# Two-layer transformer on eight cores: per-engine job orders, eleven staging slots, and the gather and first scores placed among the value products

## The chip, the cores and the metric

One Trainium2 chip, eight cores, one launch. Each core runs the same program on its own data, with no traffic between cores. The time is in device microseconds, that of the slowest core. TensorE (PE), VectorE (DVE), ScalarE (ACT), GpSimd (POOL) and SyncE (SP, here only the queue of transfers) each run their own stream of instructions and meet by semaphores.

## What is computed

A batch of 4 sequences of 256 tokens of width 512 goes through two layers; each is `x + attention(norm(x)) * silu(ffn(norm(x)))`:

```python
xn = _layernorm(x, axis=-1)
s = _L0_attn_ref(xn, L0_attn_wq, L0_attn_wk, L0_attn_wv, L0_attn_wo)        # 32 heads of 16, causal
g = _silu(_L0_ffn_ref(xn, L0_ffn_gate_w, L0_ffn_gate_b, L0_ffn_expert_w, L0_ffn_expert_b))  # 8 experts, argmax
x = x + s * g
xn = _layernorm(x, axis=-1)
s = _L1_attn_ref(xn, L1_attn_w_qkv, L1_attn_b_qkv, L1_attn_w_dense, L1_attn_b_dense)  # 8 key heads, bias
g = _silu(_L1_ffn_ref(xn, L1_ffn_router_w, L1_ffn_A, L1_ffn_B))             # top 2 of 4 LoRA experts
x = x + s * g
```

Both attentions rotate q and k by position. The softmax of layer 0 is over scores with no further mask than the causal one; in layer 0 each token takes the one expert with the largest gate.

## The kernel before

A core has one sequence and one half of its tokens for the output: layer 0 is computed for all 256 tokens (two tiles of 128: tile 0, tile 1), layer 1 only for the 128 queries of tile 1, with keys and values of both tiles. Products are made of float16 pairs: each factor is split into a high and a low part, and three products (hi·hi, lo·hi, hi·lo) are added in PSUM, so a projection is 12 matmuls (three times four chunks of 128) of up to 512 columns (`product`, L1137). Only layer 0's q projection is taken from the staged float32 weights (`whole_product`, L1148).

Weights arrive as float32 in 32 pieces of up to 1024 columns (512 KB), which SP loads into six staging slots in turn, each once the piece six places ahead has been used up. ACT makes a piece's high part (`split`, L516), then DVE its low part (L715), counted by the semaphores `w_hi` and `w_lo`. The order of the pieces: q (two, used as they are), the small weights (gate, router, LoRA A), k (two), v (two), biases, 16 for the experts, `o0` two, `kv1` one, `q1` two, `o1` two, `w_b`. The constants (cosines, the index row, the identity matrix) come in one transfer after x and ahead of the pieces.

`build` writes one block per engine, and all call `program`: a list of jobs `start`, then `run0` (layer 0's attention in 8 groups of four heads, and beside group k the product of one expert), a list `between`, `run1` (layer 1's attention, 8 groups) and `end`. `start` and `between` are one list for all engines; an engine runs those jobs in which it has a part, in that order. The jobs of the start: `norm0` (statistics L719, `rstd` by POOL's `pow` L460, `xn` L733), `turn` (transposes L1350, ACT L528, DVE L858), `keep_warm` (products of ones that nothing reads, L1124), `natural` (float16 parts of the normed x for the gather, ACT L569, DVE L863), `proj` (a projection, with its rotation on ACT L542 and DVE L895), `stack` (high part ACT L563, a second copy ACT L565, low part POOL L476), `small` (gate logits), `choose` (argmax, DVE L740 to L762), `ranks` (where in the sorted order each token goes: PE L1385, DVE L769 to L778), and then, inside `run0`, `sel`, `gather` (tokens in expert order, L1400), `chosen` (transposes for the way back). `run0` on PE turns a group's queries and keys (L1170, L1188), makes scores (L1209 to L1221) whose row maxima DVE takes (L1006), turns queries with their maxima (ACT `qmT` L629), makes the transposed scores (L1236 to L1251), which ACT exponentiates twice (L640 float16, L648 float32), with POOL's low part L484; then values (L1278 to L1282), outputs on DVE (L1016, L1024), the chunk's turn (L1297), and the expert product (L1157), combined on DVE (L935).

The transition holds out0 (attention output product), y (the combined experts), gate, weigh, resid, the norm of layer 1, turns, projections with bias (L1162), `queries` and `keys` (copies that lay out q and k for layer 1), and `choose` of layer 1 (DVE L740 to L804, which ends in `r_bias` L800; ACT's `r_exp` L590). `high` is ACT's part of a split alone. `beside1` names what runs beside the groups of layer 1: `keys` and `queries` of what is left, `gates` and the weight splits beside the last two groups. `out1` is the last product; its first three matmuls (chunks in which aT is there) lie inside the last groups.

The same job's PSUM bank comes from its place in the list (`banked`).

## Time and profile before

| | |
|---|---|
| median of 3 runs | 182.71 us (182.56 to 182.96) |
| profiled execution | 182.21 us |
| span of its slowest core (4) | 180.5 us |
| spans of all cores | 177.4 to 180.5 us |
| mean granted clock of TensorE | 0.779 to 0.792 |

The page gives busy times of the engines and slices of the span; the chain of waits tells what was released by what. A timeline has one line for an instruction or a run of like ones: start in us, duration, engine, line, operation, tiles, and in brackets the idle time before it and what released it. For matmuls the durations of a run overlap a little. `PEclk` in a windows view is the granted clock, 1.0 being the full 2.4 GHz.

### The profile page before, as it was taken

The page shows a single profiled execution, that of the slowest core. Times are in us where ns is not written, and L with a number is a line of the kernel's source. Part 1 is how long each engine was busy: PE and PEld are TensorE (multiplying, and loading weights), DVE is VectorE, ACT ScalarE, POOL GpSimd, SP SyncE. Part 2 cuts the span into 40 slices and gives each one's busy share as a digit, 9 for nine tenths or more (in the row PEclk, how much of TensorE's full clock was granted, in tenths as well). Part 3 has the DMA queues.
Part 4 walks back from the last instruction along what each step waited for, and adds up shares of the span by engine and source line. Part 5 has one row for each costly group of instructions (what it writes and reads, how often), then busy time and mean ns, then how long its engine had stood idle before and what let it go on. Part 6 is the DMA issues. An engine that isn't in the chain of part 4 may idle for free.

```text
span 180.5 us, 3396 instructions; the slowest of 8 cores (177.4 to 180.5 us)
## 1 busy us (share of the span) xinstructions
PE 150.4 (83%) x1273; PEld 84.7 (47%) x1273; DVE 120.7 (67%) x248; ACT 108.9 (60%) x155; POOL 57.1 (32%) x56
## 2 busy tenths in 40 slices
PE   3799689797999996998898899966997787875770
PEld 1354234374556572755465355322665365642420
DVE  3768682469797885768496555979448945469523
ACT  3096836669889879497767813415247587765010
POOL 7500602220155161524426124011112076777000
PEclk9999857888888888888888888888588888886555
DMA  4991899600747453343616410000000000000001
GB/s 129 254 310 63 228 253 311 200 3 19 216 117 174 143 152 121 115 124 108 182 54 212 164 36 4 0 0 0 0 0 5 0 0 4 0 4 2 0 2 62
DMA packets 5201, 17.01 MB, mean 94 GB/s; under 512 B 576, under 2 KB 832, under 8 KB 5184
## 3 DMA queue, kind: packets, MB, share of 16 engines
q1 hardware_dynamic: 5184, 16.78, 31.0%
q8 instruction: 11, 0.18, 0.4%
q14 instruction: 6, 0.05, 0.1%
HBM read 16.52 MB, written 0.26 MB: 93 GB/s over the span
## 4 chain that ended last, share of the span: by engine, by line
PE 68%; DVE 14%; ACT 7%; issue 5%; DMA 3%; SPq 0%; POOL 0%; DVEq 0%
PE psBW L1157 13%; PE psS L1137 9%; PE psO L1137 5%; PE psBW L1137 4%; DMA const<-in_const 3%; PE psS L1221 3%; ACT p_his L640 3%; PE psT L1170 2%; DVE w_o L715 2%; PE psBW L1251 2%; PE psBW L1239 2%; PE psBW L1247 2%; PE psBW L1148 2%; PE psO L1282 2%; PE psO L1280 2%
## 5 line engine op out<-in xcount | busy, mean ns | idle before, releaser
L1157 PE MATMUL psBW<-w_all,xs 128*128 128x512 f16 x96 | 26.6, 436 | 3.8 <-DVE aT L1039 3.8
L484 POOL TENSOR_TENSOR p_lo<-p,p_his 128x1536 f16<-128x1536 f32 (+1 forms) x7 | 18.8, 2688 | 32.9 <-ACT p L648 32.9
L1006 DVE TENSOR_REDUCE qs<-psS 128x2 f16<-128x512 f32 (+1 forms) x40 | 26.2, 691 | 3.7 <-PE psS L1221 2.6
L715 DVE SCALAR_TENSOR_TENSOR w_all<-slots,w_all 128x1024 f16<-128x1024 f32 x20 | 25.2, 1260 | 2.4 <-ACT w_all L516 2.4
L516 ACT ACTIVATE w_all<-slots 128x1024 f16<-128x1024 f32 x20 | 21.1, 1056 | 0.7 <-DMA slots<-in_w_qkv 0.7
L648 ACT ACTIVATE p<-psBW 128x1536 f32<-128x1536 f32 (+1 forms) x16 | 19.7, 1234 | 0.0
L640 ACT ACTIVATE p_his<-psBW 128x1536 f16<-128x1536 f32 (+1 forms) x14 | 17.7, 1266 | 2.7 <-PE psBW L1251 2.2
L1157 PEld LDWEIGHTS psBW<-w_all,xs 128*128 (+1 forms) x96 | 10.1, 108 | 18.0 <-issue 17.9
L484 POOL TENSOR_TENSOR w_o<-p,p_his 128x1536 f16<-128x1536 f32 (+1 forms) x4 | 11.0, 2741 | 17.6 <-ACT p L648 17.6
L935 DVE SCALAR_TENSOR_TENSOR ffn<-psBW,mine,ffn 128x512 f32 (+1 forms) x8 | 6.0, 751 | 14.5 <-PE psBW L1157 14.5
L1137 PE MATMUL psS<-w_o,aT 128*128 128x512 f16 x36 | 12.4, 492 | 1.2 <-DVE aT L1039 1.2
L629 ACT ACTIVATE qmT<-psT 128x512 f16<-128x512 f16 (+1 forms) x16 | 7.8, 490 | 8.1 <-PE psT L1170 8.1
L1278 PEld LDWEIGHTS psO<-vs,p_his 128*128 128x128 f16 x144 | 11.8, 99 | 1.8 <-issue 1.8
L1278 PE MATMUL psO<-vs,p_his 128*128 128x17 f16 x144 | 12.6, 173 | 0.0
L1280 PEld LDWEIGHTS psO<-vs,p_his 128*128 128x128 f16 x144 | 11.5, 98 | 1.8 <-issue 1.8
L1280 PE MATMUL psO<-vs,p_his 128*128 128x16 f16 x144 | 12.3, 171 | 0.0
L1219 PE MATMUL psS<-mask_qk,identb 128*128 128x256 bf16 x32 | 9.7, 303 | 1.3 <-issue 0.9
L476 POOL TENSOR_TENSOR qs<-p,qs 128x512 f16<-128x512 f32 (+1 forms) x4 | 4.2, 1044 | 20.2 <-ACT qs L563 20.2
L1170 PE MATMUL psT<-ident,qs 128*128 128x128 f16 x80 | 9.3, 237 | 1.4 <-DVE qs L1006 1.0
L1016 DVE RECIPROCAL recip<-psO 128x8 f32<-128x8 f32 (+1 forms) x16 | 3.1, 193 | 9.0 <-PE psO L1282 9.0
L1170 PEld LDWEIGHTS psT<-ident,qs 128*128 128x128 f16 x80 | 6.1, 105 | 6.4 <-issue 2.8
L1124 PE MATMUL psO<-ones 128*128 128x512 f16 x15 | 5.6, 540 | 2.8 <-DVE ones L1106 2.8
(240 smaller groups left out, 346.8 us busy)
## 6 DMA issues: line engine op xcount, KB each, us to landing
slots<-in_w_exp SPq DMA_DIRECT2D x16, 512.0 KB, 4.6
slots<-in_w_qkv SPq DMA_DIRECT2D x6, 512.0 KB, 8.4
slots<-in_w_o SPq DMA_DIRECT2D x4, 512.0 KB, 4.2
slots<-in_w_q SPq DMA_DIRECT2D x2, 512.0 KB, 4.1
x<-in_x SPq DMA_DIRECT2D x2, 256.0 KB, 3.6
slots<-in_w_kv SPq DMA_DIRECT2D x1, 512.0 KB, 4.0
slots<-in_bias SPq DMA_DIRECT2D x1, 256.0 KB, 5.1
slots<-in_w_b SPq DMA_DIRECT2D x1, 256.0 KB, 4.1
```

The source lines that it names most:

```text
L484: pool.tensor_tensor(low_place(x)[:, 0:w], exact_place(x)[:, 0:w], high_place(x)[:, 0:w], ALU.subtract).then_inc(s["p_lo"], 1)
L516: act.activation(dst[:, 0], src, ACT.Copy, scale=WS).then_inc(s["w_hi"], 1)
L640: act.activation(high_place(x), src, ACT.Exp, scale=scale).then_inc(s["p_hi"], 1)
L648: act.activation(exact_place(x), src, ACT.Exp, scale=scale).then_inc(s["p32"], 1)
L715: dve.scalar_tensor_tensor(out=dst[:, 1], in0=src, scalar=WS, in1=dst[:, 0], op0=ALU.mult, op1=ALU.subtract).then_inc(s["w_lo"], 1)
L1006: dve.tensor_reduce(out, src, AX.X, ALU.max, negate=True).then_inc(s["s_max"], 1)
L1137: last_ = pe.matmul(out, lhs[:, i, c, at], w[:, j, c, lo:lo + out.shape[1]], start=start and (c, i, j) == steps[0], stop=(c, i, j) == step ...
L1157: last_ = pe.matmul(out, xs[i][c][:, at], w[:, j, c, :], start=(c, i, j) == steps[0], stop=(c, i, j) == steps[-1])
L1170: last = pe.transpose(tT[:, at:at + P], q[:, t, h:h + 2, :].rearrange("p h k -> p (h k)"), ident16[:])
L1219: pe.matmul(bank[:, :, P:SEQ], identb[:], mask_qk[:].unsqueeze(1).broadcast_to([P, 2, P]), start=True, stop=False, skip_group_check=True)
L1278: pe.matmul(o_ps[:, i, h, :], high_place(x)[:, at:at + P], vs[l][:, kt, v, 0:HD + 1], start=kt == 0, stop=False, skip_group_check=True)
L1280: pe.matmul(o_ps[:, i, h, 0:HD], high_place(x)[:, at:at + P], vs[l][:, kt, v, HD + 1:VW], start=False, stop=False, skip_group_check=True)
```

## The change

Each engine gets its own list for the start and for the transition (`start_pe`, `start_act`, `start_dve`, `start_pool`, `between_pe` and so on), with PSUM banks named per job; the engines no longer share an order. Besides the new order there are these edits:

- Five more staging slots lie in the space of `w_o0` and `w_qkv1`, which is free until late; pieces 6 to 10 go there with no wait. The constants follow the two q pieces and no longer hold the identity, which POOL builds.
- On DVE the `ones` memset is first, the identity's casts are next, and the norm is tile 0 whole, then tile 1 whole.
- `natural`'s high part goes from ACT to POOL; layer 0's second copies in `stack` from ACT to DVE (job `again`).
- The gathered `xs` lies in a part of `w_o1`, not over `xT`; so `sel`, both gathers and the first turn and scores can stand between or ahead of the value products; `chosen` goes behind the first transposed scores, and POOL's low part of group 0 waits for it.
- The warming matmuls: 12 to 10, 3 to 2, and 6 to 4.
- Splits: `kv1` and the first piece of `q1` come ahead of the last expert's combination on DVE, the second ahead of the last chunk; ACT likewise. Both pieces of `o1` are split on DVE beside group 6 of layer 1 (before: one in the transition), ACT's second and that of `w_b` in the transition, and `out1` waits for both.
- `choose` of layer 1 goes from the transition to beside group 2.
- PE's transition: out0's rest of tile 1, y of tile 0, out0 of tile 0 and its rest (before: out0 of tile 0 first).

```diff
-        xT_at = nc.sbuf_base - 2 * CH * SEQ * 2
-
-        xs = [[nc.alloc_sbuf_tensor_at(f"xs{i}{c}", [P, SEQ], F16, offset=xT_at + 2 * SEQ * (CH * i + c)) for c in range(CH)] for i in range(2)]
+        xs_at = w_o1_at + 2 * 3 * 512
+        xs = [[nc.alloc_sbuf_tensor_at(f"xs{i}{c}", [P, SEQ], F16, offset=xs_at + 2 * SEQ * (CH * i + c)) for c in range(CH)] for i in range(2)]
...
+        def slot_no(i):
+
+            return i if i < SLOTS + EXTRA else (i - SLOTS - EXTRA) % SLOTS
+
+        def piece_ahead(i):
+
+            return i - SLOTS - EXTRA if i < 2 * SLOTS + EXTRA else i - SLOTS
+
+        def slot_at(n):
+            if n < SLOTS:
+                return slots[:, n, :]
+            half, n = (late[0], n - SLOTS) if n < SLOTS + 2 else (late[1], n - SLOTS - 2)
+            return half[:, SLOT * n:SLOT * (n + 1)]
+
...
+        start_dve = [("turn", 0, 0), ("flags",), ("turn", 0, 1), ("natural",), ("weights", 4), ("proj", 0, 0, 0), ("weights", 5), ("proj", 0, 1, 0), ("small", 0), ("choose", 0),
+                     ("weights", 7), ("proj", 0, 0, 1), ("ranks",), ("again", 0, 0), ("again", 1, 0), ("proj", 0, 1, 1), ("again", 0, 1), ("again", 1, 1), ("proj", 0, 0, 2), ("weights", 8)]
...
+        beside1 = {0: [(6, "keys", 1), (0, "queries", 1)], 2: [(0, "choose", 1)], GROUPS - 2: [(0, "gates"), (0, "weights", until["o1"])], GROUPS - 1: [(0, "weights", N)],
+                   GROUPS: [(3, "mid"), (1, "delta")]}
...
-            sp.dma_start(const[:], a["const"]).then_inc(s["const"], 16)
             for i in range(N):
-                if SLOTS <= i < SLOTS + WHOLE:
-
-                    sp.wait_ge(s["proj0"], TILES)
-                elif i >= SLOTS:
-
-                    sp.wait_ge(s["w_lo"], halves(i - SLOTS + 1))
+                if i == WHOLE:
+                    sp.dma_start(const[:], a["const"]).then_inc(s["const"], 16)
+                if i >= SLOTS + EXTRA:
+                    if piece_ahead(i) < WHOLE:
+
+                        sp.wait_ge(s["proj0"], TILES)
+                    else:
+
+                        sp.wait_ge(s["w_lo"], halves(piece_ahead(i) + 1))
...
+            pool.memset(ident32, 1.0).then_inc(s["ident"], 1)
             pool.memset(minus_half[:], -0.5).then_inc(s["masks"], 1)
+            pool.wait_ge(s["ident"], 1)
+            pool.affine_select(out=ident32, in_=ident32, compare_op=ALU.is_ge, fill=0.0, base=0,
+                               pattern=[[-1, P]], channel_multiplier=1).then_inc(s["ident"], 1)
+            pool.wait_ge(s["ident"], 2)
+            pool.affine_select(out=ident32, in_=ident32, compare_op=ALU.is_ge, fill=0.0, base=0,
+                               pattern=[[1, P]], channel_multiplier=-1).then_inc(s["ident"], 1)
...
-                split(until["kv1"])
+                split(until["q1"])
                 job(0, "split_y", 1)
                 chunk_hi(these[GROUPS - 1])
-                split(until["q1"])
...
+                split(until["q1"] - 1)
                 job(7, "expert", EXPERTS)
                 job(0, "split_y", 1)
                 outputs(these[GROUPS - 1])
+                split(until["q1"])
                 chunk_lo(these[GROUPS - 1])
-                split(until["q1"] - 1)
...
+            dve.memset(ones[:], XS).then_inc(s["ones"], 1)
             for i in range(2):
                 dve.memset(kT[i][BLK:P, :, 0, :], 0.0)
                 dve.memset(kT[i][0:BLK, :, 1, :], 0.0)
             for l in range(2):
                 dve.memset(vs[l][:, :, :, HD:HD + 1], 1.0)
             dve.memset(logits[1][:, :, LORA:8], NEG)
-            dve.memset(ones[:], XS).then_inc(s["ones"], 1)
+
+            dve.wait_ge(s["ident"], 3)
+            dve.tensor_copy(ident16[:], ident32)
+            dve.tensor_copy(identb[:], ident32).then_inc(s["made"], 1)
 
             for t in range(TILES):
                 dve.wait_ge(s[f"x_in{t}"], 16)
                 norm_stats(0, t)
                 norm_var(0, t, t + 1, t + 1)
-
-            dve.wait_ge(s["const"], 16)
-            dve.tensor_copy(ident16[:], ident32)
-            dve.tensor_copy(identb[:], ident32).then_inc(s["made"], 1)
-            program(job, run0, run1)
+                norm_x(0, t)
+            program(job, start_dve, run0, between_dve, run1)
...
+                    pe.wait_ge(s["w_lo"], halves(until["o1"]))
                     pe.wait_ge(s["at_lo1"], hi // 3)
...
-                turn_qk(these[0])
-                for x in banked(lead, (2,)):
-                    job(*x)
+                job(2, "sel")
+                job(3, "gather", 0)
+                job(5, "gather", 1)
                 pe.wait_ge(s["first"], 1)
                 loaded.append(pe.value_load(first[0:1, 0:1], min_val=1, max_val=EXPERTS))
+                turn_qk(these[0])
+                job(6, "proj", 0, 1, 2, hi=STEPS // 2)
                 scores(these[0], 0, 2)
                 turn_qk(these[1])
-                job(6, "chosen")
+                job(6, "proj", 0, 1, 2, lo=STEPS // 2)
                 scores(these[0], 2, 3)
```

What this makes of the order on three engines follows. Names: `ones` is the operand of the warming matmuls, `stats`, `mv`, `var_eps` and `xn` are the norm's, a semaphore `s_x_in0` is a tile of x that has landed, `s_rstd0` POOL's root.

DVE at the start of the program, before:
```order
L1106 MEMSET ones 128x128
L719 BN_STATS stats<-x 128x6 [waits s_x_in0]
L725 BN_AGGR mv<-stats 128x2 [waits s_bn0]
L728 TENSOR_SCALAR var_eps<-mv 128x1 [waits s_mv0]
L719 BN_STATS stats<-x 128x6 [waits s_x_in1]
L725 BN_AGGR mv<-stats 128x2 [waits s_bn0]
L728 TENSOR_SCALAR var_eps<-mv 128x1 [waits s_mv0]
L1114 CAST ident<-const 128x128 [waits s_const]
L1115 CAST identb<-const 128x128
L733 TENSOR_SCALAR xn<-x,mv,rstd 128x512 [waits s_rstd0] x2
```

and in the changed kernel:
```order
L1147 CAST ident<-ident 128x128 [waits s_ident]
L1148 CAST identb<-ident 128x128
L748 BN_STATS stats<-x 128x6 [waits s_x_in0]
L754 BN_AGGR mv<-stats 128x2 [waits s_bn0]
L757 TENSOR_SCALAR var_eps<-mv 128x1 [waits s_mv0]
L762 TENSOR_SCALAR xn<-x,mv,rstd 128x512 [waits s_rstd0]
L748 BN_STATS stats<-x 128x6 [waits s_x_in1]
L754 BN_AGGR mv<-stats 128x2 [waits s_bn0]
L757 TENSOR_SCALAR var_eps<-mv 128x1 [waits s_mv0]
L762 TENSOR_SCALAR xn<-x,mv,rstd 128x512 [waits s_rstd0]
```

The casts went from behind both tiles' statistics to ahead of them and read the new identity, and `xn` of tile 0 now stands ahead of tile 1's statistics.

PE from the last value product to the load of the first loop bound, before (`p_lo` holds the permutation, `ffn` the normed x for the gather):
```order
L1137 MATMUL psS<-w_all,xT 128x512 [waits s_w_lo,s_rope0]
L1137 MATMUL psS<-w_all,xT 128x512 x11
L1170 MATMUL psT<-ident,qs 128x128 [waits s_cleared0,s_flags,s_qk_again0,s_qk_lo0]
L1170 MATMUL psT<-ident,qs 128x128 x3
L1188 MATMUL psT<-ident,ks 128x128 x4
L1405 MATMUL psS<-chosen,p_lo 128x8 [waits s_v_lo0]
L1405 MATMUL psS<-chosen,p_lo 128x8 x3
L1400 MATMUL psBW<-p_lo,ffn 128x256 [waits s_perm,s_nat_hi,s_rope0,s_logits0]
L1400 MATMUL psBW<-p_lo,ffn 128x256 x7
L1400 MATMUL psBW<-p_lo,ffn 128x256 [waits s_perm,s_nat_lo,s_v_lo0,s_rope0]
L1400 MATMUL psBW<-p_lo,ffn 128x256 x7
L1504 TENSOR_LOAD first [waits s_first]
```

and in the changed kernel, behind the first value product:
```order
L1449 MATMUL psS<-chosen,p_lo 128x8 [waits s_perm]
L1449 MATMUL psS<-chosen,p_lo 128x8 x3
L1444 MATMUL psBW<-p_lo,ffn 128x256 [waits s_perm,s_nat_hi,s_rope0,s_logits0]
L1444 MATMUL psBW<-p_lo,ffn 128x256 x7
L1444 MATMUL psBW<-p_lo,ffn 128x256 [waits s_perm,s_nat_lo,s_xt_lo0,s_rope0]
L1444 MATMUL psBW<-p_lo,ffn 128x256 x7
L1549 TENSOR_LOAD first [waits s_first]
L1549 ISA x2
L1209 MATMUL psT<-ident,qs 128x128 [waits s_cleared0,s_flags,s_qk_again0,s_qk_lo0]
L1209 MATMUL psT<-ident,qs 128x128 x3
L1227 MATMUL psT<-ident,ks 128x128 x4
L1176 MATMUL psO<-w_all,xT 128x512 [waits s_w_lo,s_rope0]
```

`sel` (L1449), the gathers (L1444) and the load moved ahead of the first turn, and the second value product (`psO<-w_all,xT`) comes behind that turn, in two halves.

ACT at the beginning of layer 1 (`qmT` are turned queries, `p_his` and `kT` the softmax's float16 place, `p` its float32 one), before:
```order
L563 ACTIVATE qs<-p 128x16x16 [waits s_rope1]
L565 ACTIVATE qs<-p 128x16x16
L590 ACTIVATE r_exp<-logits,r_bias 128x4 [waits s_r_bias]
L606 ACTIVATE w_all<-psO 64x4x256 [waits s_off_diag,s_keys1]
L629 ACTIVATE qmT<-psT 128x2x128 [waits s_t2]
L640 ACTIVATE p_his<-psBW 128x1024 [waits s_pv,s_st]
L629 ACTIVATE qmT<-psT 128x2x128 [waits s_t2]
```

and in the changed kernel, three groups later:
```order
L677 ACTIVATE p<-psBW 128x1024 [waits s_p_lo_rest,s_p_lo]
L669 ACTIVATE p_his<-psBW 128x1024 [waits s_pv,s_st]
L658 ACTIVATE qmT<-psT 128x2x128 [waits s_t2]
L677 ACTIVATE p<-psBW 128x1024 [waits s_p_lo_rest,s_p_lo]
L619 ACTIVATE r_exp<-logits,r_bias 128x4 [waits s_r_bias]
L669 ACTIVATE kT<-psBW 128x1024 [waits s_pv,s_st]
L658 ACTIVATE qmT<-psT 128x2x128 [waits s_t2]
```

`r_exp`, which waits for `r_bias`, moved from ahead of the second `keys` copy to ahead of group 2's softmax.

## Rows read from the trace of the kernel before

**Rows 1.** The list of cores: span, mean granted clock.

```profile
core 4: 180.5 us, clock 0.789
```

**Rows 2.** Timeline of PE at the start, core 4.

```profile
2.82 4.77 PE L1124 MATMUL psO<-ones 128*128 128x512 f16 x12 [2.82 <-DVE ones L1106]
...
23.43 0.19 PE L1385 MATMUL psS<-below,ones 128*128 128x8 f16 x2 [2.32 <-issue]
...
23.66 4.62 PE L1137 MATMUL psO<-w_all,xT 128*128 128x512 f16 x12
28.11 3.32 PE L1137 MATMUL psBW<-w_all,xT 128*128 128x512 f16 x12
...
36.02 0.26 PE L1405 MATMUL psS<-chosen,p_lo 128*128 128x8 f16 x4 [0.92 <-DVE vs L923]
...
42.30 0.44 PE L1170 MATMUL psT<-ident,qs 128*128 128x128 f16 x4 [1.03 <-DVE qs L1006]
```

**Rows 3.** Windows, core 4: stretch, us, PE busy (instructions), PEclk, DMA share, GB/s.

```profile
25.00:26.00 1.00, 1.00 (x4) 0.50 1.07 315
126.00:128.00 2.00, 2.00 (x13) 0.56 0.00 0
```

**Rows 4.** Timeline of PE in the transition, core 4.

```profile
121.20 0.75 PE L1350 MATMUL psBW<-const,xn 128*128 128x128 f32 x4 [1.80 <-DVE xn L733]
...
125.28 0.43 PE L1162 MATMUL psO<-bias,ones 1*128 1x256 f16 x2 [1.76 <-DVE w_qkv L715]
125.64 2.30 PE L1137 MATMUL psO<-w_qkv,xT 128*128 128x256 f16 x12
...
131.50 1.75 PE L1137 MATMUL psS<-w_qkv,xT 128*128 128x256 f16 x12
```

**Rows 5.** The same window of PE on core 0.

```profile
126.00:128.00 2.00, 2.00 (x16) 0.81 0.00 0
```

**Rows 6.** Timeline of DVE before group 0's softmax, core 4.

```profile
35.27 0.69 DVE L923 SCALAR_TENSOR_TENSOR vs<-psS,vs 128x512 f16<-128x512 f32 x1 [2.28 <-ACT vs L547]
...
41.56 0.68 DVE L1006 TENSOR_REDUCE qs<-psS 128x2 f16<-128x512 f32 x1
```

**Rows 7.** Timeline of POOL and DVE at the norm, core 4.

```profile
5.43 0.55 POOL L460 TENSOR_TENSOR rstd<-var_eps,minus_half 128x1 f32<-128x1 f32 x1 [0.76 <-DVE var_eps L728]
...
7.28 0.33 DVE L1114 CAST ident<-const 128x128 f16<-128x128 f32 x1 [0.93 <-DMA const<-in_const]
...
7.60 1.25 DVE L733 TENSOR_SCALAR xn<-x,mv,rstd 128x512 f32<-128x512 f32 x2
```

**Rows 8.** Timeline of PE at the first turn, core 6.

```profile
8.37 0.63 PE L1350 MATMUL psBW<-const,xn 128*128 128x128 f32 x4 [1.50 <-DVE xn L733]
```

**Rows 9.** The page's groups: count | busy, mean ns | idle before.

```profile
L715 DVE SCALAR_TENSOR_TENSOR w_all<-slots,w_all 128x1024 f16<-128x1024 f32 x20 | 25.2, 1260 | 2.4 <-ACT w_all L516 2.4
```

**Rows 10.** Timeline of DVE, ACT in layer 1's first groups, core 4.

```profile
137.98 0.17 DVE L740 MAX8 top<-logits 128x8 f32<-128x8 f32 x1
...
148.35 0.18 DVE L1016 RECIPROCAL recip<-psO 128x4 f32<-128x4 f32 x1 [1.33 <-PE psO L1282]
...
139.11 0.30 ACT L590 ACTIVATE r_exp<-logits,r_bias 128x4 f32<-128x4 f32 x1 [0.56 <-DVE r_bias L800]
...
147.69 1.02 ACT L640 ACTIVATE kT<-psBW 128x1024 f16<-128x1024 f32 x1
149.21 0.38 ACT L629 ACTIVATE qmT<-psT 128x256 f16<-128x256 f16 x1 [0.50 <-PE psT L1170]
```

**Rows 11.** Timeline of PE, DVE, POOL at the tail, core 4.

```profile
163.57 1.23 PE L1137 MATMUL psS<-w_o,aT 128*128 128x512 f16 x3
167.93 0.45 PE L1297 MATMUL psT<-const,attn 128*128 128x128 f32 x1 [3.12 <-DVE attn L1024]
...
165.24 2.19 DVE L715 SCALAR_TENSOR_TENSOR w_o<-slots,w_o 128x1024 f16<-128x1024 f32 x1
...
165.19 1.16 POOL L484 TENSOR_TENSOR kT<-p,p_his 128x512 f16<-128x512 f32 x1
```

143 lines of the change are left out of this document (78 added, 65 removed).

## Prediction, made before the changed kernel was run

> **What bounds the kernel now.** I read the list of cores first: the slowest, core 4, spans 180.5 us, and the executions' time is set by it [rows 1]. Then TensorE's (PE's) row in the slices of the page: it is nearly full wherever the loops run, so what can be won is PE's own idle time and what PE loses to its clock. Then PE's timeline from the start to expert 0, and over the transition between the layers. Two places stand out. After the k product of tile 0 PE waits 2.32 us for the expert choice (`ranks`, L1385), and the 12 matmuls behind that wait take 4.62 us, where the next 12 of the same form take 3.32 [rows 2]: the granted clock was 0.50 there, which is the lower of its two levels, 1.2 GHz of 2.4 [rows 3]. In the transition PE waits 1.80 us for tile 1's norm and, after six warming matmuls, 1.76 us for a split of `w_qkv` on VectorE (DVE) [rows 4]. There too the clock falls on core 4, to 0.56 in 126 to 128 us [rows 3]. On core 0 it was granted 0.81 in the same stretch [rows 5], so this loss differs from core to core. The loops between, over 8 head groups each, keep their order, and I count them as a shift.
>
> **The start: what goes.** The new PE order puts both k products' work around `ranks` so that the choice chain on DVE has 12 matmuls of tile 0's k product (3.32 us) as cover before PE asks for it; the weights of that product no longer come behind the bias piece but in slots of their own. The wait of 2.32 goes: **-2.3**. With it goes the low clock behind it: 4.62 - 3.32 = 1.30, **-1.3** [rows 2]. Behind the value products PE waited 0.92 for the value's low part and 1.03 for maxima, and 0.3 for another maximum between them, 2.2 together [rows 2]. In the new order `sel`, both gathers and the first turn lie ahead of the second half of the v product, so the 0.92 is covered. But DVE now takes tile 1's low value part (0.69) ahead of the third maximum of group 0 (0.68) [rows 6], and ScalarE's (ACT's) high part comes before both, for about as long again. Of these 2.0 us PE has 0.3 us of work beside, so 1.7 of new idle time stands against 2.2 of old: **-0.5**.
>
> **The start: what comes.** GpSimd (POOL) now builds the identity, one memset and two selects of 128x128, ahead of its first `pow`. The trace shows no such select. Below, the cost is nothing, since POOL was idle for 0.76 us before its first `pow`; above, it is two of the 0.55 us that the tiny `pow` took [rows 7], 1.1. And `norm_x` of tile 0 now stands on DVE ahead of tile 1's statistics, so tile 1's chain (statistics, `pow` 0.55, `norm_x` half of 1.25) is serial. DVE waited 0.93 for the constants and then cast the identity (0.33) ahead of both `norm_x` [rows 7]; that goes, a gain of up to 0.9. I take **+0.3**, between -0.9 and +1.1, since tile 1's `pow` is 0.55 on a chain that is now serial. The work that the start adds elsewhere is hidden: the value pieces in five more slots are loads with no wait; the four second copies on DVE, each at most the 0.68 of an instruction of that width [rows 6], are asked for by the turn that PE reaches only after both gathers; ACT gets this time back. The start together: -2.3 - 1.3 - 0.5 + 0.3 = **-3.8**.
>
> **The clock at the start** is the largest unknown. PE has 10 warming matmuls from about 1.1 us (the `ones` memset is now DVE's first), 4.77 us for 12 before [rows 2], so they end near 5.4. Tile 0's turn comes near 7.1 and is short; tile 1's waits for its own `norm_x`, near 9.0; two warming matmuls follow. That is 1.7 us of idle time, 0.5 of work and 1.8 of idle time ahead of the 7 us of whole q products. Before, core 6 had 1.50 us of idle time there with no fall behind it [rows 8]; 2.32 us was followed by a fall, and so were 1.80 and 1.76 with 1.75 of work between them [rows 2, 4]. The new pattern is nearest to that last one, shorter work between two idle times of the same size. If the clock falls, one fall cost 1.3 in the 12 matmuls of [rows 2], where part of it also fell on idle time and on tiny matmuls; had all of the 4.62 us run at half speed, it would be 2.3. Between these I take **+1.7** for one stretch; the clock low through both q products is about +3.5; held, it is 0. I take one stretch.
>
> **The transition.** The `w_qkv` split for which PE waited 1.76 us (L1162 behind DVE L715 [rows 4]) is now done before the last expert is mixed, in the idle time of DVE. **-1.8**. The products behind it ran at the lower clock: the first 12 matmuls took 2.30 and the third 12 took 1.75 [rows 4]; with the turn and the second product between them (0.3 and 0.2) that is 1.05. Without the second idle time I take the clock as held: **-1.0**. What is late next is tile 0's norm on DVE, which lies beside tile 1's product. The splits that moved ahead cost DVE 1.26 us each [rows 9]; they delay `split_y` and the last chunk by some 1.2 us, and y's products of tile 1 by as much. PE has out0's rest of tile 1 and y(0) ahead of them, so I count it at nothing; if that cover fails it is +1.2. Together **-2.8**.
>
> **Choice of layer 1.** It leaves DVE's path ahead of the first maxima, where it took 1.13 us up to `r_bias` [rows 10]. ACT however now has the last split of `w_o1` and that of `w_b` (half as wide) ahead of the second `keys` copy; with each no longer than DVE's 1.26 [rows 9] they can hold up to 1.9 us of it, and PE's first scores of layer 1 wait for that copy. So between -1.1 and +0.8, and I take **-0.4**. Its new place is a wait: in group 2 of layer 1 ACT's `r_exp` (was L590) stands **ahead of** group 2's softmax and waits for `r_bias`, which DVE computes behind the outputs of group 0. Before, DVE took 1.13 us from the first MAX to `r_bias` (137.98 to 139.11), the outputs of group 0 began at 148.35, so MAX can start at 148.75 and `r_exp` at 149.9, ending about 150.1. But the softmax of group 2 began at 147.69 and the next `qmT` copy on ACT at 149.21 [rows 10]. The softmax thus ends at 151.1; queued behind it on ACT are `qmT` of group 3 and the exact exponentials, and PE's transposed scores wait for `qmT`. From 149.21 to 151.05: **+1.8**. For less: PE is not far from its limit in these rounds, so a part may be caught up; the bounds are 0 and 2.4 (the whole of 147.69 to 150.1).
>
> **The tail.** Both `w_o1` pieces are now split together at the last group but one, and `out1` waits for all of them, where PE before did three matmuls of it (1.23 us) ahead of that split and inside a wait of 3.12 [rows 11]. One split took 2.19 beside POOL's subtraction of 1.16 [rows 11], the second takes the undisturbed mean of 1.26 [rows 9], 1.1 of it behind the end of the first. It ends near 168.5 in place of 167.4; then PE does the three matmuls, and the turn of the chunk comes at 169.85 in place of 167.93: **+1.9**. Its bounds are +1.1 and +2.4.
>
> **The sum.** -3.8 - 2.8 - 0.4 + 1.8 + 1.9 = -3.3, with the clock held at the start. The profiled execution took 182.21 us (its span 180.5, with 1.7 around it), 0.5 less than the median of 182.71. By its own time the sum gives 178.9; carried to the median, **179.4**. With one stretch of low clock at the start, +1.7: **181.1**. That is my forecast.
>
> **A rule of the Trainium skill beside a row.** The DVE split at 165.24 took 2.19 us, against a mean of 1.26 for its kind, while POOL's subtraction ran from 165.19 for 1.16 us [rows 9, 11]: they did not run side by side. The Trainium skill ("SBUF — State Buffer", section "Who interferes with whom") says that a DVE instruction with two SBUF inputs, or a copy in a two-port mode, and a GpSimd instruction that reads SBUF exclude one another for the whole of an instruction; by that rule the trace agrees, and the new second copies on DVE would exclude POOL's low parts.
>
> **The rivals.**
> - *The clock is held* (two idle times of 1.7 and 1.8 are each below 2.32, as core 6's 1.50 was): 179.4. Chance 0.22.
> - *One stretch low*, the forecast: 181.1. Chance 0.38.
> - *Two stretches low*, because the q products follow both idle times: 181.1 + 1.8 = 182.9. Chance 0.20.
> - *Slower.* As before, and the new idle time of 1.7 us ahead of expert 0 brings the clock down again, for the 1.3 of [rows 2]: 184.2. It decides as soon as idle time of 1.7 is enough where 1.50 was not [rows 8]. Chance 0.08.
> - *The choice is free*, the `r_exp` wait being caught up by PE's idle time in later groups: 181.1 - 1.8 = 179.3. Chance 0.07.
> - *The second copies collide.* POOL's four low parts of the stacks last 1.16 each (the same shape as in [rows 11]), 4.6 in all, while the turn that needs the copies leaves about 2.6 of slack behind `sel` and the gathers. The overrun of 2.0 falls on PE: 183.1. Chance 0.05. The change not doing what it says (pieces as late as before in spite of the slots) would give back the 2.3 of the wait ahead of `ranks` and end near the same time.
>
> **The numbers.** The range runs from a held clock with half of `r_exp` caught up (179.4 - 1.0) to the collision: 178.4 to 183.4; it leaves out the slower rival and single mishaps. Faster means below 182.34 and slower above 183.08, 0.37 us either way, about what a measurement of this kernel can tell from no change. Faster: 0.22 + 0.07 + nearly all of 0.38 = 0.66. The two-stretch case lies within: 0.17 the same. Slower: 0.08 + 0.05 and the upper part of the two-stretch case, 0.17.
>
> **What would show it.** In the changed kernel: no PE wait ahead of `ranks`, expert 0 starting 3.8 us earlier (2.1 with one stretch low); the granted clock between 7 and 16 us; no wait for `w_qkv` in the transition and a clock above 0.8 behind it; ACT's idle time before `r_exp` in group 2 released by `r_bias`; PE's wait before the chunk's turn near the end at over 3 us. The forecast is wrong if the clock stays full at the start, if the later waits are hidden, or if DVE's new order makes another operand late.

## The result, and the profile after

The changed kernel takes 180.69 us in the median of four runs (176.66 to 182.7), the kernel before 182.63 (182.48 to 182.96). Runs in which some cores lagged at a lower granted clock, and the profiled one, are left out of the comparison, which rests on 176.66 and two further runs of 176.73 and 178.36: the ratio is 0.9703, 95% interval 0.9635 to 0.9771, which is 177.2 us. Forecast was 181.1, range 178.4 to 183.4: faster, as forecast, but by 5.4 us and not by 1.5, and outside the range (the median of all four, 180.69, would lie inside it). In the two longest runs two cores stay at a lower granted clock for the whole program. In the profiled execution, 179.44 us, none does; the spans of its cores are 170.7 to 176.6.

The list of cores, to be set beside [rows 1] (span, mean granted clock of TensorE):

```profile
core 0: 175.8 us, clock 0.892
...
core 2: 170.7 us, clock 0.937
...
core 4: 176.6 us, clock 0.892
```

0.789 has become 0.892. The windows of core 4 show where (stretch, us, PE busy, PEclk, DMA share, GB/s); first of the kernel before, then of the changed one:

```profile
60.00:70.00 10.00, 8.57 (x84) 0.81 0.43 124
```

```profile
60.00:70.00 10.00, 8.07 (x105) 1.00 0.62 162
100.00:110.00 10.00, 8.45 (x66) 0.89 0.01 2
110.00:120.00 10.00, 9.36 (x41) 0.77 0.00 0
140.00:150.00 10.00, 7.25 (x81) 0.59 0.01 2
```

In the profiled run of the kernel before, the grant drops from 1.00 to 0.81 on every core between 13 and 16.5 us, during the float32 q products or as they end, on cores 0 and 1, 2 and 3, 4 and 5, 6 and 7 within half a microsecond of one another. It stays there but for stretches at 0.50 [rows 3]. In the changed kernel it is 1.00 from 16 us to the end of layer 0. That is the main result, and the prediction never asked about it.

PE's timeline at the start, core 4, answering to [rows 2]:

```profile
1.13 4.39 PE L1163 MATMUL psO<-ones 128*128 128x512 f16 x10 [1.13 <-DVE ones L1138]
7.38 0.63 PE L1389 MATMUL psBW<-ident,xn 128*128 128x128 f32 x4 [1.86 <-DVE xn L762]
10.23 1.12 PE L1389 MATMUL psS<-ident,xn 128*128 128x128 f32 x4 [2.22 <-DVE xn L762]
...
11.99 5.38 PE L1187 MATMUL psS<-slots,p_his 128*128 128x512 f32 x8
17.21 3.60 PE L1187 MATMUL psBW<-slots,p_his 128*128 128x512 f32 x8
...
24.43 0.19 PE L1429 MATMUL psS<-below,ones 128*128 128x8 f16 x2 [0.43 <-issue]
...
24.65 2.75 PE L1176 MATMUL psO<-w_all,xT 128*128 128x512 f16 x12
...
40.49 0.40 PE L1209 MATMUL psT<-ident,qs 128*128 128x128 f16 x4 [1.72 <-DVE qs L1042]
```

The wait ahead of `ranks` shrank from 2.32 to 0.43, and the 12 matmuls behind it from 4.62 to 2.75. The new idle time ahead of group 0's turn is 1.72, as worked out (1.7), and it ends as worked out, on the third maximum. The first q product takes 5.38 against 3.60 for the second, with the grant at 0.50 until past 15 us: +1.8, as forecast (+1.7). But it starts at 11.99, where the prediction's +0.3 on the 10.10 of the kernel before gives 10.4. DVE's timeline says why (answering to [rows 7]):

```profile
2.58 2.11 DVE L1147 CAST ident<-ident 128x128 f16<-128x128 f32 x1
...
4.91 0.69 DVE L748 BATCH_NORM_STATS2 stats<-x 128x6 f32<-128x512 f32 x1 [0.16 <-DMA x<-in_x]
...
7.15 0.69 DVE L748 BATCH_NORM_STATS2 stats<-x 128x6 f32<-128x512 f32 x1
...
8.91 1.26 DVE L762 TENSOR_SCALAR xn<-x,mv,rstd 128x512 f32<-128x512 f32 x1 [0.67 <-POOL rstd L483]
```

The statistics of tile 1 begin only behind the normed x of tile 0, and the normed x of tile 1 comes at 8.9 to 10.2, 1.3 us behind [rows 7].

In the transition (PE, core 4) the wait for `w_qkv` of [rows 4] is gone, and another stands 12 us ahead of it, with the low clock behind it:

```profile
106.43 0.41 PE L1336 MATMUL psBW<-ident,attn 128*128 128x128 f32 x2 [1.55 <-DVE attn L1060]
...
112.73 3.66 PE L1176 MATMUL psS<-w_o,aT 128*128 128x512 f16 x12
...
118.33 0.37 PE L1201 MATMUL psO<-bias,ones 1*128 1x256 f16 x2 [0.64 <-DVE xT L886]
```

DVE had two `w_qkv` splits (101.44, 2.35 us) ahead of the last outputs:

```profile
101.44 2.35 DVE L744 SCALAR_TENSOR_TENSOR w_qkv<-slots,w_qkv 128x1024 f16<-128x1024 f32 x2
```

In layer 1 ACT waits for `r_bias`, then PE for `qmT` (answering to [rows 10]; ACT, then PE):

```profile
141.14 0.30 ACT L619 ACTIVATE r_exp<-logits,r_bias 128x4 f32<-128x4 f32 x1 [2.31 <-DVE r_bias L829]
141.34 1.00 ACT L669 ACTIVATE kT<-psBW 128x1024 f16<-128x1024 f32 x1
142.25 0.38 ACT L658 ACTIVATE qmT<-psT 128x256 f16<-128x256 f16 x1
...
142.68 0.61 PE L1282 MATMUL psBW<-qmT,w_all 128*128 128x128 f16 x4 [2.27 <-ACT qmT L658]
```

and at the tail PE waits 5.02 us for both `w_o1` splits before any of `out1`, where in [rows 11] it did three of its matmuls first and then waited 3.12. From the end of the group's work to the chunk's turn it is 6.3 us (158.84 to 165.11) in place of 4.4 (163.57 to 167.93):

```profile
163.86 1.46 PE L1176 MATMUL psS<-w_o,aT 128*128 128x512 f16 x3 [5.02 <-DVE w_o L744]
165.11 0.42 PE L1336 MATMUL psT<-ident,attn 128*128 128x128 f32 x1
...
160.48 3.32 DVE L744 SCALAR_TENSOR_TENSOR w_o<-slots,w_o 128x1024 f16<-128x1024 f32 x2
```

To compare kernels I read the same six marks in PE's and ACT's timelines: expert 0's first matmul, the first `w_o0` product behind the last expert, the first scores of layer 1, the fourth and the eighth `qmT` of layer 1, and the end. The table has the start of expert 0 and the lengths of the stretches after it, in us:

| kernel, core | expert 0 | layer 0 loop | transition | to 4th qmT | to 8th | to the end | span |
|---|---|---|---|---|---|---|---|
| before, 4 | 45.77 | 63.33 | 28.92 | 11.19 | 12.51 | 18.78 | 180.5 |
| changed, 4 | 44.30 | 58.48 | 27.22 | 12.25 | 14.71 | 19.64 | 176.6 |
| e1, 4 | 44.14 | 57.99 | 26.82 | 10.54 | 11.64 | 16.77 | 167.9 |
| e2, 2 (at 0.81) | 42.00 | 63.72 | 25.54 | 12.50 | 12.50 | 19.74 | 176.0 |
| e3, 4 | 43.17 | 58.45 | 24.65 | 10.65 | 11.65 | 19.73 | 168.3 |
| e4, 4 | 43.69 | 58.49 | 27.95 | 12.25 | 11.64 | 17.88 | 171.9 |
| e7, 4 | 43.76 | 58.45 | 27.94 | 10.65 | 11.65 | 17.55 | 170.0 |
| e9, 4 | 42.72 | 58.45 | 25.46 | 10.65 | 11.65 | 17.67 | 166.6 |
| e10, 4 | 41.22 | 58.46 | 25.46 | 10.65 | 11.64 | 18.17 | 165.6 |
| e11, 4 (at 0.81) | 42.11 | 63.54 | 26.22 | 11.60 | 12.52 | 18.11 | 174.1 |
| e11, 0 | 40.93 | 58.45 | 25.45 | 10.65 | 11.64 | 18.68 | 165.8 |

Of the 3.9 us between the spans of the first two rows the loop brings 4.85, the start 1.5, the transition 1.7; layer 1 up to the 8th `qmT` gives 3.3 back and the tail 0.9.

### The profile page after: what moved, and what is told of

It reads as the page before. It is cut to its first block, busy times and chain, and to the rows that moved or that the text cites. A ratio compares the mean times of both kernels' runs of the same rounds, so it can differ in the third digit from the quotient of the medians.

```text
span 176.6 us, 3400 instructions; the slowest of 8 cores (170.7 to 176.6 us)
## 1 busy us (share of the span) xinstructions
PE 137.3 (78%) x1268; PEld 79.9 (45%) x1268; DVE 129.1 (73%) x252; ACT 105.6 (60%) x150; POOL 61.1 (35%) x60
## 4 chain that ended last, share of the span: by engine, by line
PE 44%; DVE 27%; ACT 11%; issue 10%; POOL 3%; DMA 2%; DVEq 0%; POOLq 0%; ACTq 0%
PE psBW L1196 9%; PE psS L1176 7%; DVE w_all L744 3%; PE psS L1187 3%; DVE w_o L744 3%; DMA x<-in_x 2%; ACT w_all L548 2%; DVE qs L1042 2%; PE psBW L1187 2%; PE psS L1260 2%; PE psBW L1481 2%; PE psT L1209 2%; ACT qmT L658 2%; ACT p_his L669 2%; PE psO L1321 2%
## 5 line engine op out<-in xcount | busy, mean ns | idle before, releaser
L1196 PE MATMUL psBW<-w_all,xs 128*128 128x512 f16 x96 | 22.1, 379 | 5.2 <-DVE aT L1075 5.2
L744 DVE SCALAR_TENSOR_TENSOR w_all<-slots,w_all 128x1024 f16<-128x1024 f32 x16 | 23.0, 1440 | 0.2 <-ACT w_all L548 0.2
L548 ACT ACTIVATE w_all<-slots 128x1024 f16<-128x1024 f32 x16 | 16.9, 1056 | 0.0
L1196 PEld LDWEIGHTS psBW<-w_all,xs 128*128 (+1 forms) x96 | 9.1, 98 | 16.2 <-issue 6.2
L1209 PE MATMUL psT<-ident,qs 128*128 128x128 f16 x80 | 8.7, 224 | 5.1 <-DVE qs L1042 1.7
L1209 PEld LDWEIGHTS psT<-ident,qs 128*128 128x128 f16 x80 | 5.5, 99 | 10.1 <-ACT qmT L658 4.0
L1176 PEld LDWEIGHTS psS<-w_o,aT 128*128 128x128 f16 x36 | 3.9, 119 | 11.6 <-DVE w_o L744 5.1
```

The lines of the kernel that those rows point to most:

```text
L548: act.activation(dst[:, 0], src, ACT.Copy, scale=WS).then_inc(s["w_hi"], 1)
L744: dve.scalar_tensor_tensor(out=dst[:, 1], in0=src, scalar=WS, in1=dst[:, 0], op0=ALU.mult, op1=ALU.subtract).then_inc(s["w_lo"], 1)
L1176: last_ = pe.matmul(out, lhs[:, i, c, at], w[:, j, c, lo:lo + out.shape[1]], start=start and (c, i, j) == steps[0], stop=(c, i, j) == step ...
L1196: last_ = pe.matmul(out, xs[i][c][:, at], w[:, j, c, :], start=(c, i, j) == steps[0], stop=(c, i, j) == steps[-1])
L1209: last = pe.transpose(tT[:, at:at + P], q[:, t, h:h + 2, :].rearrange("p h k -> p (h k)"), ident16[:])
```

## The experiments

**What sets the level of the grant.** Theory: the warm, unbroken start (many warming matmuls, no pause before the q products) brings the lasting 0.81. Rival: the order of the rest does. A cold start below is one with few warming matmuls.

*e1*, the old order with a cold start:

```diff
-            keep_warm(psO[:], 12)
+            keep_warm(psO[:], 3)
```

> The kernel before with 3 warming matmuls ahead of the first turn in place of 12, nothing else. Theory: the granted clock of the rest of the program is set by what TensorE does up to 16 us. In the kernel before it works without a long pause into the q products and falls from 1.00 to 0.81 near 15 us, for good; in the changed kernel two pauses of about 2 us put the q products at 0.50, and from 16 us the grant is 1.00. So here the q products run partly at 0.50 (+2 us), then the layer 0 loop runs at 1.00 and gives back about 4.9 us: 179 to 180 against 182.6. Rival, that the new order or the lighter load of the whole start keeps the clock up: the grant still falls to 0.81, and the time is 182.6 + 2 = 184.6 or unchanged.

Four runs: 169.59, 171.02, 183.64, 183.89. In the profiled one (169.59) no core is at 0.81:

```profile
core 4: 167.9 us, clock 0.930
core 5: 165.7 us, clock 0.969
```

```profile
60.00:70.00 10.00, 8.10 (x122) 1.00 0.61 193
```

The theory holds in sign and is too small in size: not 3 but 13 us where every core keeps 1.00, since the whole program gains and not the loop alone. In two of four runs nine warming matmuls fewer make the *old* order faster than the changed kernel's best run (176.66); in the other two, where one and two pairs of cores are at 0.81, the time is 1.2 to 1.4 us above that of the kernel before beside it (182.45).

The kernel before was run 29 times beside the experiments of this section, on four chips. All eight cores are at 0.81 in 14 of these runs; in 15 one to three pairs of cores keep 1.00, and in none all do. The 44 cores that keep it span 163.4 to 168.8 us, 165.8 in the mean, the 188 others 179.6: the level is worth 14 us to a core. This allows a comparison at one level, which the times do not give. In the six runs of the changed kernel the 44 cores that keep 1.00 span 170.7 to 176.9, 173.4 in the mean, and the 4 at 0.81 span 179.4. So at the same lasting level the new order is 7.6 us *slower* on cores at 1.00, and no faster (179.4 for 179.6) on those at 0.81. The profiled runs of *e1* and the changed kernel show where, as means of eight cores: expert 0 starts 0.1 earlier, then the loop takes 0.5 more, the transition 0.5, the stretch to the 4th `qmT` 1.7, to the 8th 2.1, the end 2.5. The 5.4 us of the result are what the level gives, less what the new waits and the low clock behind them cost.

*e2*, the changed order with a warm start (and a bank for the new job):

```diff
-            keep_warm(psO[:], 10)
+            keep_warm(psO[:], 16)
...
-        start_pe = [("turn", 0, 0), ("turn", 0, 1),
+        start_pe = [("turn", 0, 0), ("keep_warm", 8), ("turn", 0, 1),
```

> The changed kernel with 16 warming matmuls in place of 10 ahead of the first turn and 8 more between the two turns, so that TensorE has no pause before the q products. Theory that the start sets the later clock: the q products run at 1.00 (about 2 us less), but the grant falls to 0.81 near 15 us as in the kernel before, and the loop takes about 4.9 us more: 180 to 181 against 177.2 of the changed kernel; that would also be the worth of the new order at the old clock, about -2. Rival, that the new order keeps the clock: 1.00 throughout, 175.

Four runs: 175.61, 179.49, 179.65, 181.3. In the profiled one (179.65) cores 2 and 3 alone fell to 0.81, with spans of 176.0 and 177.7; the other six end at 168.7 to 171.6. Neither side wins whole: a pair is at 0.81 in three of these four runs, against two of six of the changed kernel, too few to tell apart, and never on all cores. On core 2, at the old level, expert 0 starts at 42.00 where it did at 45.27 before: -3.3, with -3.8 forecast for the start.

*e8*, the kernel before with half of the q products left out:

```diff
-                for c in range(CH):
+                for c in range(0, CH, 2):
```

> The kernel before with every second matmul of the float32 q products left out (two of four chunks), so that part of q is missing from the sum; warming as before. Theory: the lasting fall to 0.81 near 13 to 16 us comes from the 7 us of float32 products at full clock on all cores; with 3.5 us of them the grant stays at 1.00 in the loop, and the time is 182.5 - 5.3 for the loop and some 1 to 2 for the start: 175 to 176. Rival: the level falls to 0.81 whatever the q products are (the other products of the start bring it): 181 to 182.

Six runs: 167.69 and 168.64, and four from 178.29 to 179.87; in the profiled one cores 2 and 3 are at 0.81 and no other. The kernel before, run seven times beside it, has four pairs at 0.81 in six runs and three in one; here it is three, two, one, one, none and none. The amount of q work takes part in the fall, but does not make it alone.

*e6* and *e7* have both repairs of layer 1 (below, with *e5*) and start warm (as *e2*) or cold:

```diff
-            keep_warm(psO[:], 10)
+            keep_warm(psO[:], 3)
...
-        start_pe = [("turn", 0, 0), ("turn", 0, 1), ("keep_warm", 2), ("proj", 0, 0, 0),
+        start_pe = [("turn", 0, 0), ("turn", 0, 1), ("proj", 0, 0, 0),
```

> As the kernel with both repairs, and 16 warming matmuls ahead of the first turn and 8 between the turns, so that the q products run at 1.00 at once. Theory: expert 0 starts 2 to 2.5 us earlier than with 10 and 2, so 169.3 if every core keeps 1.00 afterwards; but without the pauses a pair of cores falls to 0.81 in the q products in most executions, and then the loop costs that pair 5.3 more: 174 to 175. Rival, that warming and the later level have nothing to do with one another: no more executions with a core at 0.81 than with 10 warming matmuls, and a median near 169.

> As the kernel with both repairs, but 3 warming matmuls in place of 10 ahead of the first turn and none behind the turns. Theory: what costs at the start is the grant of 0.50 from 8 to 15 us, which follows on work that stops; with hardly any work before, the grant never falls to 0.50, as in the kernel before with 3 warming matmuls, where the first q product took 3.7 to 4.9 us against 5.4 here; so 0.5 to 1 less than with 10: about 170.8. Rival: cold products cost as much as throttled ones, within 0.4 of the kernel with both repairs.

Warm: 176.92 (176.75 to 177.15, five runs), and this time all eight cores are at 0.81 in the profiled run, three pairs in each of the others. Cold: 172.01, 171.89, 172.17 and once 177.62, against 173.35 with 10 warming matmuls (172.78 to 173.66 and once 177.92). All ran on one chip: a pair at 0.81 in five of five runs warm, in one of four cold and one of four with 10. At the old level the new order, repaired and warm, takes 176.9 against 182.6: 5.7 us, of which (means of the profiled cores) the start has 2.6, the transition 2.9 and the loop nothing. That is not free of the clock, since a part is stretches at 0.50 that no longer come.

*e7* misses its 170.8. Its theory holds for the grant, which is 1.00 on all cores from 1 to 18 us, but not for the work: the first q product still takes 4.74 to 6.11 us there, 5.5 in the mean, against 5.0 with 10 warming matmuls. It only begins 0.9 us earlier, and expert 0 starts 0.4 earlier. The rest of the 1.3 us is not explained.

*e11* is *e10* (below), the fastest of all, with the warm start and nothing else changed:

> As the kernel with both repairs, the splits moved and the norm together, but with 16 warming matmuls ahead of the first turn, 8 between the turns and 2 behind, in place of 3 and none: nothing but the warming differs from the kernel at 168.75. Theory: the warm start brings the lasting 0.81 on all or most cores, the loop costs 5.3 us more there and the rest of the program some 2 more, against 1 to 2 gained in the q products: 174 to 176. Rival, that warming does nothing to the later level: 167 to 168.

176.85 (176.51 to 177.0, six runs) against 168.75 cold. Cores 4, then 0, of the profiled run:

```profile
14.00:16.00 2.00, 2.00 (x6) 0.87 1.02 312
16.00:18.00 2.00, 2.00 (x10) 0.81 0.94 314
60.00:70.00 10.00, 8.57 (x106) 0.81 0.46 155
```

```profile
14.00:16.00 2.00, 2.00 (x7) 1.00 1.06 336
16.00:18.00 2.00, 2.00 (x29) 1.00 0.90 289
60.00:70.00 10.00, 8.21 (x96) 1.00 0.36 120
```

This is the cleanest pair: 23 warming matmuls more, 0.7 us won at expert 0 on a core that keeps the level (41.62 to 40.93 on core 0), and 8.1 us lost in the time, in every run. The two ran on different chips, so the chip is a rival here; *e6* and *e7* have none, and *e12*, cold and on the chip of *e11*, has no core at 0.81 in four runs. Cores 4 and 5 fall together near 15 us, within the q products; 6 and 7 together only near 68 us:

```profile
core 4: 174.1 us, clock 0.813
core 5: 174.7 us, clock 0.812
core 6: 171.3 us, clock 0.856
core 7: 171.4 us, clock 0.855
```

*e12*, the changed kernel with the cold start of *e7* alone:

> The changed kernel with 3 warming matmuls in place of 10 ahead of the first turn and none behind the turns, nothing else: the 0.50 of 8 to 15 us goes with its cause. Theory: as between the two kernels with both repairs (173.35 to 172.1), 1.2 to 1.5 less than the changed kernel's undisturbed 177: 175.5 to 176, and cores at 0.81 in at most one execution in four. Rival: in this order the idle time is what protects the level, so the lasting 0.81 comes back: 180 or more.

177.4 (176.34 to 177.74), ratio to before 0.9692 (0.9601 to 0.9783), no core at 0.81 in any of four runs. The rival falls, but the gain of 1.2 is missing in the time. It is missing in the spans as well: their mean is 172.6 to 174.4 in the four runs, and 172.9 in each of the three behind the 177.2. Expert 0 starts 0.7 earlier in the mean of the profiled runs (43.07 for 43.74). The slowest core, 7, has the low clock both in the transition and behind the `r_exp` wait (27.19 and 14.76, as core 4 of the changed kernel); why nothing of the 0.7 arrives is not shown.

**The terms of layer 1.** *e3*, the choice back in the transition:

```diff
-        beside1 = {0: [(6, "keys", 1), (0, "queries", 1)], 2: [(0, "choose", 1)], GROUPS - 2: ...
+        beside1 = {0: [(6, "keys", 1), (0, "queries", 1)], GROUPS - 2: ...
```

with `("choose", 1)` behind the last `stack` of `between_act` and behind `small` of `between_dve`.

> The changed kernel with the choice of layer 1 (its chain on VectorE and r_exp on ScalarE) back at the end of the transition. Theory: the wait of 2.31 us of ScalarE for r_bias and TensorE's 2.27 us for qmT in group 2 go, against about 0.4 to 0.6 us more ahead of the first maxima: 175.5 against 177.2. Rival, that the later groups catch the wait up: within 0.4 of 177.2.

173.88 (173.53 to 175.71), ratio to before 0.956 (0.946 to 0.9661): 3.3 less than the changed kernel, twice as much as expected. The wait itself is 1.60 (12.25 to 10.65 up to the 4th `qmT`; 11.19 in the kernel before, at 0.81). Behind it comes the low clock: the next stretch takes 14.71 on core 4 in the changed kernel and 11.65 here. That price differs from core to core: 12.77 to 14.85, 13.8 in the mean, in the changed kernel, 11.63 to 14.83 in *e4*, whose choice stands in the same place, and 11.64 or 11.65 on all eight cores here.

*e4*, one `w_o1` split early:

```diff
-                       ("proj", 1, 1, 0), ("turn", 1, 0), ...
+                       ("weights", until["o1"] - 1), ("proj", 1, 1, 0), ("turn", 1, 0), ...
...
-                    pe.wait_ge(s["w_lo"], halves(until["o1"]))
+                    pe.wait_ge(s["w_lo"], halves(until["o1"] - (hi <= 6)))
```

> The changed kernel with the first w_o1 piece split on VectorE in the transition, as in the kernel before, and out1's first six matmuls waiting for that piece alone. Theory: TensorE's wait of 5.02 us ahead of out1 shrinks by the 1.1 us of one split, and the 1.2 us of three matmuls go ahead of it as before, so about -2: 175.2. Rival, that the split is only paid elsewhere, ahead of the rotation of the first layer 1 projection: within 0.4 of 177.2.

176.2 (174.85 to 178.5). The place behaves as expected, the three matmuls run ahead of the wait, and that is 3.67 where it was 5.02:

```profile
155.75 0.81 PE L1176 MATMUL psS<-w_o,aT 128*128 128x512 f16 x3
160.22 0.45 PE L1336 MATMUL psT<-ident,attn 128*128 128x128 f32 x1 [3.67 <-DVE attn L1060]
```

The stretch is 1.8 shorter on core 4, but the transition, where the split now stands, is 0.7 longer (27.95 for 27.22), so the rival has a part. The median is 1.0 below 177.2, with a scatter of 3.6: in the time this repair is not settled. *e5* has both:

> The changed kernel with both repairs: choice of layer 1 back in the transition, and the first w_o1 piece split there, with out1's first six matmuls waiting for it alone. Theory: the two terms are apart in time and add, 173.5 (choice back alone) less 1.9 to 2.0 = 171.6. Rival: with both jobs in the transition VectorE becomes late there and the second repair brings nothing: 173.5.

173.35, ratio to before 0.9476 (0.9444 to 0.9509). That is 0.5 below *e3*'s 173.88, and 1.5 by the two ratios, whose intervals overlap: between the rival's nothing and the theory's 1.9. In the means of the profiled cores the end is 2.4 shorter than in *e3* and the transition 0.5 longer. Its cores with a low clock in the transition end at 170.6 to 170.9, the others at 164.8 to 167.7: the next thing to look at was the transition.

**The transition and the start.** *e9*, on top of *e7*:

```diff
-                split(until["q1"] - 1)
                 job(7, "expert", EXPERTS)
                 job(0, "split_y", 1)
                 outputs(these[GROUPS - 1])
-                split(until["q1"])
                 chunk_lo(these[GROUPS - 1])
+                split(until["q1"] - 1)
...
-   ("norm1", 1), ("gate", 0), ("weigh", 0),
+   ("norm1", 1), ("gate", 0), ("weights", until["q1"]), ("weigh", 0),
```

> As the kernel with both repairs and 3 warming matmuls, and on VectorE the three w_qkv splits out of the way of the last outputs of layer 0: two of them behind the last chunk, the third between gate and weigh of tile 0. The price that the prediction put at nothing is tested: in the changed kernel TensorE waits 1.55 us for these outputs, and behind that wait the granted clock falls near 110 us on most cores. Theory: the wait goes and the grant holds, so the stretch from the last expert to the first scores of layer 1 takes about 25.5 us on all cores in place of 27.5 to 28: 170 against 172.1. Rival: the splits only delay gate and norm of the transition instead: 172.

170.52 (170.22 to 170.79), ratio 0.9331 (0.9295 to 0.9366). The wait is gone, on core 4 the turn of the last outputs follows at once (compare 106.43 above):

```profile
103.18 0.41 PE L1335 MATMUL psBW<-ident,attn 128*128 128x128 f32 x2
```

The transition takes 25.46 for 27.94. But new waits of 1.37 and 1.50 for norm and turn stand there. The profiled run of *e7* tells the two apart. All its cores wait 1.55 us for the last outputs; on six the clock falls behind that and the transition takes 27.9, on cores 2 and 5 it does not, and it takes 25.4, as in *e9*. Core 4, then core 2, of *e7*:

```profile
105.87 0.41 PE L1336 MATMUL psBW<-ident,attn 128*128 128x128 f32 x2 [1.56 <-DVE attn L1060]
...
111.51 4.29 PE L1176 MATMUL psS<-w_o,aT 128*128 128x512 f16 x12
```

```profile
106.77 0.41 PE L1336 MATMUL psBW<-ident,attn 128*128 128x128 f32 x2 [1.55 <-DVE attn L1060]
...
110.68 2.75 PE L1176 MATMUL psS<-w_o,aT 128*128 128x512 f16 x12
```

So the wait as such is only moved, as the rival had it; all of the 2.5 us is the low clock, which *e9* has on no core (25.45 to 25.47 on all eight). *e10* has in addition:

```diff
                 norm_var(0, t, t + 1, t + 1)
-                norm_x(0, t)
+            for t in range(TILES):
+                norm_x(0, t)
```

> As the kernel with the splits moved, and the norm of layer 0 in the old order: statistics of both tiles, then the normed x of both. In the changed kernel the second tile's turn came at 10.2 us against 9.0 before. Theory: the serial chain costs 1.3 to 2 us there, so q products and expert 0 start 1 to 1.5 us earlier and the end as well: 168.5 to 169. Rival: an earlier and denser start brings cores to 0.81 more often and the gain is lost in most executions (176 and more).

168.75 (168.37 to 168.9), ratio 0.9235 (0.9198 to 0.9272), the fastest kernel here, though only 0.8 below the best run of the old order with a cold start (169.59, *e1*); the q products begin at 9.15 on core 4 (11.30 in *e9*), expert 0 at 41.22 (42.72):

```profile
7.35 1.08 PE L1389 MATMUL psBW<-ident,xn 128*128 128x128 f32 x4 [4.76 <-DVE xn L762]
8.25 1.12 PE L1389 MATMUL psS<-ident,xn 128*128 128x128 f32 x4
9.15 5.13 PE L1187 MATMUL psS<-slots,p_his 128*128 128x512 f32 x8
```

## Why the prediction was right and wrong

The step that failed is the one on the loops: "The loops between, over 8 head groups each, keep their order, and I count them as a shift." The order was kept, the clock was not. The loop went from 63.33 to 58.48, -4.85, which had no term in the sum. The time behind it, 177.2 for the 181.1 of the forecast, lies outside the range for that. I had read 0.81 as the kernel's clock and looked only for falls below it; that the first 13 us of the trace before stand at 1.00 was there to be seen in the windows. All my clock cases moved the time by the length of a low stretch at the start, while its real effect went the other way: a colder start leaves the level at 1.00 more often (on all cores in two of four runs of *e1*, in none of 29 of the kernel before; in three of four of *e7* and none of five of *e6*; in all of *e10* and none of *e11*).

That the kernel came out faster, as forecast, is luck. The sum of moved waits was to give 1.5 us at the old level; the four cores of the changed kernel at that level end 0.2 us earlier than those of the kernel before, and at 1.00 the new order is slower (above). On core 4 of the profiled runs the terms come to: start -1.5 for a forecast -2.1, loop -4.85 for nothing, transition -1.7 for -2.8, layer 1 up to the 8th `qmT` +3.3 for +1.4, tail +0.9 for +1.9; together -3.9 for -1.6.

The Trainium skill ("TensorE: Matmul & The Clock Gate", section "Part 1: The HAM clock gate (the "warmup" mystery)") tells of a peak-current limiter that takes a die to 13/16 of the clock once a third core of it runs dense matmuls, and holds it while the load lasts. 13/16 is the 0.81 of the traces, and by that rule the trace before agrees: all cores fall. Not so the others: in 15 of 29 further runs of the same kernel a pair or more kept 1.00, in *e2* cores 2 and 3 fell while 0 and 1 stayed at 1.00, in *e11* 4 and 5 some 50 us ahead of 6 and 7, and in *e10* eight cores ran the same loop at 1.00 throughout. In all 89 runs whose cores are on record both cores of a pair fall to 0.81 or neither does. Here the level goes by pairs of cores, and how warm the start is changes how often it comes. The measurement stands.

By the prediction's own steps:

- *Wait ahead of ranks, -2.3, and the low clock behind it, -1.3.* 2.32 to 0.43, and 4.62 to 2.75, 1.9 each; right in the mechanism, and 0.6 of the second is the level (the next product takes 2.75 where it took 3.32).
- *Idle time around the value products, 1.7 for 2.2.* 1.72, by the chain that was named; right. But beside it PE waits 1.26 for POOL's low part of the keys and 0.76 for DVE's copy of them, not foreseen: 3.7 in all, so +1.5 and not -0.5.
- *+0.3 for the new head of the norm.* Mis-sized: the q products begin 1.9 later. With a cold start the serial norm costs 2.2 at the q products and 1.5 at expert 0 (*e9* to *e10*).
- *Low clock in the q products, +1.7.* 5.38 against 3.60: +1.8; right in size. But the grant does not tell it all: on core 1 it is 1.00 from 1 to 18 us, and the product takes 4.92; and in *e10*, where it takes 5.13 from 9.15 us on, core 4 has 1.00 from 9 to 14 us.
- *Transition, -2.8.* It shrank by 1.7, on a faster clock; against *e1*, at the same level, it is 0.5 longer in the mean. The cover that was counted on for the early splits failed: "if that cover fails it is +1.2". The wait is 1.55, but what it costs is the low clock behind it, 2.5 on the cores that have it and nothing on the others (*e7* to *e9*).
- *Choice, +1.8 and -0.4.* The stretch to the 4th `qmT` gives 1.60 (*e3*), right; the low clock behind the wait added 3.1 on core 4 and 2.1 in the mean of the cores, so the term was too small: 3.3 in the time. The -0.4 does not show: with the choice back the transition takes 24.61 to 27.28 on the eight cores, against 24.64 to 27.23.
- *Tail, +1.9.* The chunk's turn comes 6.3 us behind the group's work in place of 4.4: 1.9, by the two splits that were named (3.32 us); *e4* gives 1.8 back.
- *The collision of second copies with POOL*: seen, in small, and not tried by itself. The query copies took 1.46 for two and the key copies 0.28 to 0.29 each; the turn waited 1.26 for POOL's low part.

What stays open is why the level falls where it does. Warming raises the number of cores that fall, half the q work lowers it, the same kernel can do either, and partners fall together; no run here separates the float32 form from the plain load, nor shows what the two cores of a pair share. That the changed kernel keeps the level more often than the old one is seen (2 of 24 pairs low in its six runs, 94 of 116 before), but which of its edits does it was not tried. That *e9* and *e10* kept the level in all of their four runs each may be chance in part. Why the same wait is followed by 0.50 on one core and not on another is open too.

## What to carry to other kernels

Read the granted clock over the whole span before costing anything, and ask of a level below 1.00 when it began and what ran then: here one level change was worth more than all moved waits together, and less warming was faster. Compare two orders on cores of the same level: here the time said 5.4 us faster, and the cores at 1.00 said 7.6 slower. Cost a wait with the clock behind it, as a range: the low clock behind PE's waits of 1.5 to 2.3 us cost from nothing to 3 us more. And when work is moved into an idle time, look at who stands behind it on that engine: the choice, the `w_o1` split and the early `w_qkv` splits were each paid for by a wait one step further on.

## What the runs showed of the hardware

The grant has a lasting level of 0.81 that comes by pairs of cores, as told above. A granted clock of 1.00 is no promise of full speed: see the first q products of *e7*. And a cast of 128x128 on DVE has 2.11 us from 2.58 us on in its row, while POOL made its masks and clears (memsets of 0.15 to 0.45 us one after the other up to 4.6 us); the same cast took 0.33 in the kernel before [rows 7]. The cast's row stands in the result; two of POOL's beside it, then one of POOL's beside the cast of the kernel before:

```profile
2.66 0.15 POOL L459 MEMSET ks<- 128x64 f16 x1
2.74 0.45 POOL L460 MEMSET ks<- 128x416 f16 x1
```

```profile
7.26 0.27 POOL L437 MEMSET ks<- 128x208 f16 x1
```

Since POOL ran memsets beside both, its stream alone does not explain the difference, and no run tried it. It cost little here: tile 0's statistics behind the casts waited for x until 4.91 us.
